# Moving pieces of a software-pipelined second layer to other slots

## What was changed

Of each batch, the second rotary tile goes from slot -12 to -3, behind the transposes of the single-head weights, and its latents from -11 to -2. The six rotary multiplications and additions become three instructions over twice the width, with a table (-sin, cos, sin). The ranking leaves the router's slot 34 for 36. Combining the first layer's experts, its activation and its gate come one slot earlier, its statistics stay in slot -20. The exponentials of the single-head softmax leave the slot of their scores (-5) for the next. Some scan projections go to other slots and banks. The single-head weights `p1` no longer lie in `q_kind` but in the tile that the gather of expert rows fills, so the gather now waits for the transposes of `p1`. The sin table's first copy holds the opposite sign, so the subtraction is an addition.

```diff
-        cos_q, sin_q = sb("cos_q", [P, L]), sb("sin_q", [P, L])
+        turn_q = sb("turn_q", [P, 3, L])
...
-                    for table, name, half in ((t["cos_q"], "cos", even), (t["sin_q"], "sin", odd)):
+                    for n, name, half in ((0, "sin", even), (1, "cos", even), (2, "sin", odd)):
                         rows = w[name][half, :].unsqueeze(1).to_broadcast([16, 4, L])
-                        sp.dma_start(table[low:low + 64, :], rows).then_inc(t["late_in"], 16)
+                        sp.dma_start(t["turn_q"][low:low + 64, n, :], rows).then_inc(t["late_in"], 16)
...
-    gather=-25, fetch=-23, combine=-22, silu0=-21, end0=-20, roots=-20, norm=-19, turn_xn=-18, scale=-18, turn_xr=-17,
-    key=-16, queries0=-15, rows0=-14, latents0=-13, values=-13, queries1=-12, latents1=-11,
-    qk1=-6, scores1=-5, turn1=-3, average1=0,
-    attention=29, squares=30, roots2=30, scale2=31, turn2=32, router=34, gates_a=38, gates_b=39, ups_a=39, ups_b=40, ups_c=41,
+    gather=-26, fetch=-23, combine=-23, silu0=-22, end0=-21, stats=-20, roots=-20, norm=-19, turn_xn=-18, scale=-18, turn_xr=-17,
+    key=-16, queries0=-15, rows0=-14, latents0=-13, values=-13,
+    qk1=-6, scores1=-5, exps1=-4, turn1=-3, queries1=-3, latents1=-2, average1=0,
+    attention=29, squares=30, roots2=30, scale2=31, turn2=32, router=34, rank=36, gates_a=38, gates_b=39, ups_a=39, ups_b=40, ups_c=41,
     turn_gates=41, gate_hidden=44, down=46, final=47, result=48)
 SCANNED, SCAN_START, SCAN_STRIDE = 3, -14, 4
 SCAN_PIECES = {
-    10: dict(fetch=(-16, None), bc=(-14, 6), store=(-13, None), dt=(-8, 5), log=(-6, None), make_dt=(-4, None), x=(-3, 7),
-             z=(10, 5), gate=(32, None), out=(34, 7)),
+    10: dict(fetch=(-16, None), bc=(-12, 6), store=(-11, None), dt=(-8, 5), log=(-6, None), make_dt=(-4, None), x=(-3, 7),
+             z=(3, 7), gate=(32, None), out=(37, 6)),
     18: dict(fetch=(-21, None), bc=(-15, 6), store=(-14, None), dt=(-15, 5), log=(-14, None), make_dt=(-4, None), x=(-1, 7),
-             z=(2, 5), gate=(32, None), out=(33, 7)),
-    2: dict(fetch=(-28, None), bc=(-23, 6), store=(-22, None), dt=(-6, 5), log=(-5, None), make_dt=(-4, None), x=(-1, 6),
+             z=(5, 7), gate=(32, None), out=(33, 7)),
+    2: dict(fetch=(-26, None), bc=(-23, 6), store=(-22, None), dt=(-23, 5), log=(-22, None), make_dt=(-4, None), x=(-1, 6),
             z=(1, 5), gate=(32, None), out=(33, 6)),
 }
...
-        expert_out = sb("expert_out", [P, 2, J, P])
+        p1 = sb("p1", [P, 2 * L + L // 2])
+        expert_out = p1[:, 0:2 * L].rearrange("p (k j d) -> p k j d", k=2, j=J)
...
-        p1 = q_kind
...
+        turn_banks, latent_banks = (7, 5, 6), (7, 6)
...
-                    mm(claim(7, s["lat_ready"], 2 * b + tile + 1), wq_kind[:, 2, tile, :], xr_t[:],
+                    mm(claim(latent_banks[tile], s["lat_ready"], 2 * b + tile + 1), wq_kind[:, 2, tile, :], xr_t[:],
...
-                    if (b := due(slot, "queries1")) is not None:
-                        queries(b, 1)
...
-                            to = claim(5 + g, s["pt_ready"], 3 * b + g + 1)
+                            to = claim(turn_banks[g], s["pt_ready"], 3 * b + g + 1)
...
+                    if (b := due(slot, "queries1")) is not None:
+                        queries(b, 1)
...
-                        if tile == 0:
-                            act.wait_ge(s["pt_psum"], 3 * b)
...
-                    if (b := due(slot, "router")) is not None:
+                    if (b := due(slot, "rank")) is not None:
...
-                    if (b := due(slot, "scores1")) is not None:
+                    if (b := due(slot, "exps1")) is not None:
                         act.wait_ge(s["max1_ready"], b + 1)
-                        act.wait_ge(q_in[1], 96 * (b + 1))
+                        if b == 0:
+                            act.wait_ge(s["grow_parts"], J)
+                        else:
+                            act.wait_ge(s["grow_ready"], b)
...
-                        if b == 1:
-                            pool.wait_ge(s["grow_parts"], J)
-                        elif b >= 2:
-                            pool.wait_ge(s["grow_ready"], b - 1)
+                        if b >= 1:
+                            pool.wait_ge(s["pt_psum"], 3 * b)
...
-                        if b >= 1:
-                            dve.wait_ge(s["pt_psum"], 3 * b)
-                    else:
-                        dve.wait_ge(s["rope_ready"], 4 * b + 2)
-                    v.tensor_tensor(q_kind[:, 0, :], bk(5), cos_q[:], ALU.mult)
-                    v.tensor_tensor(turned[:, 0, :], bk(6), sin_q[:], ALU.mult)
-                    v.tensor_tensor(q_kind[:, 1, :], bk(5), sin_q[:], ALU.mult)
-                    v.tensor_tensor(turned[:, 1, :], bk(6), cos_q[:], ALU.mult).then_inc(s["rope_used"], 1)
+                    elif b >= 2:
+                        dve.wait_ge(s["gates_ready"], b - 1)
+                    v.tensor_tensor(q_kind[:, 0:2, :], bk(5).unsqueeze(1).to_broadcast([P, 2, L]), turn_q[:, 1:3, :], ALU.mult)
+                    v.tensor_tensor(turned[:, :, :], bk(6).unsqueeze(1).to_broadcast([P, 2, L]), turn_q[:, 0:2, :], ALU.mult).then_inc(s["rope_used"], 1)
                     dve.wait_ge(s["rope_used"], 2 * b + tile + 1)
-                    v.tensor_tensor(q_kind[:, 0, :], q_kind[:, 0, :], turned[:, 0, :], ALU.subtract).then_inc(s["rope_ready"], 1)
-                    v.tensor_tensor(q_kind[:, 1, :], q_kind[:, 1, :], turned[:, 1, :], ALU.add).then_inc(s["rope_ready"], 1)
+                    v.tensor_tensor(q_kind[:, 0:2, :], q_kind[:, 0:2, :], turned[:, :, :], ALU.add).then_inc(s["rope_ready"], 2)
...
+                    if (b := due(slot, "stats")) is not None and b >= 1:
...
+                    if (b := due(slot, "rank")) is not None:
                         dve.wait_ge(s["logits_used"], b + 1)
```

More of the change, by code:

```diff
@@ L351, in route @@
         rstd = sb("r_rstd", [P, T])
-        prob, left = sb("r_prob", [P, T, E]), sb("r_left", [P, T, E])
+        early = t["scan"]["state"][:].rearrange("p a b -> p (a b)").rearrange("p (n i e) -> p n i e", n=4, i=T)
+        prob, left, firsts = early[:, 0], early[:, 1], early[:, 2:4]
         small = sb("r_small", [P, T, 4])
-        firsts, order = sb("r_firsts", [P, 2, T, E]), sb("r_order", [P, E])
+        order = sb("r_order", [P, E])
         picked = sb("picked", [P, T, E])
@@ L1007, in layer1 @@
 def layer1(nc, sems_of_stage, bk, bank, c, x, ys, out, t):
-    vaug, wvo, scan, cos_k, sin_k, cos_q, sin_q = (t[k] for k in "vaug wvo scan_of cos_k sin_k cos_q sin_q".split())
+    vaug, wvo, scan, cos_k, sin_k, turn_q = (t[k] for k in "vaug wvo scan_of cos_k sin_k turn_q".split())
     wq_kind, wk_kind, rec_d, gate_d, xnt_d = (t[k] for k in "wq_kind wk_kind rec_d gate_d xnt_d".split())
@@ L1301, in queries @@
                 def queries(b, tile):
-                    if b == 0:
-                        keep_clock(bk(3), 6 if tile == 0 else 8)
+                    if b == 0 and tile == 0:
+                        keep_clock(bk(3), 6)
                     pe.wait_ge(s["xrt_ready"], b + 1)
@@ L1482, in _ @@
                                     gi, col = {3: (0, 0), 2: (1, 0), 0: (1, 3 * P), 1: (2, 0)}[i]
-                                    last = tr(to[:, at + (i - kt) * P:at + (i - kt + 1) * P], p1[:, gi, col + kt * P:col + (kt + 1) * P], ident[:])
+                                    last = tr(to[:, at + (i - kt) * P:at + (i - kt + 1) * P], p1[:, gi * L + col + kt * P:gi * L + col + (kt + 1) * P], ident[:])
                             last.then_inc(s["pt_psum"], 1)
+                    if (b := due(slot, "queries1")) is not None:
+                        queries(b, 1)
                     if (b := due(slot, "average1")) is not None:
@@ L1537, in latents @@
                         act.wait_ge(q_in[before % 2], 96 * (before // 2 + 1))
-                        if tile == 0:
-                            act.wait_ge(s["pt_psum"], 3 * b)
-                    af(q_kind[:, 2, :], bk(7), ACT.Copy).then_inc(s["lat_ready"], 1)
+                    af(q_kind[:, 2, :], bk(latent_banks[tile]), ACT.Copy).then_inc(s["lat_ready"], 1)
                 def silus(b, first, last_n, banks):
@@ L1627, in _ @@
                                 n = (i + 1) * P
-                                last = af(p1[:, g, at:at + n], bk(5 + g)[:, at:at + n], ACT.Exp, bias=neg_max1[:, i:i + 1],
+                                last = af(p1[:, g * L + at:g * L + at + n], bk(5 + g)[:, at:at + n], ACT.Exp, bias=neg_max1[:, i:i + 1],
                                           accum_out=den1[:, i:i + 1])
@@ L1636, in _ @@
                             act.wait_ge(s["pt_psum"], 3 * b + g + 1)
-                            af(p1_t[:, g, 0:width], bk(5 + g)[:, 0:width], ACT.Copy).then_inc(s["pt_ready"], 1)
+                            af(p1_t[:, g, 0:width], bk(turn_banks[g])[:, 0:width], ACT.Copy).then_inc(s["pt_ready"], 1)
                     if (b := late(slot, "final")) is not None:
```

## The computation

```python
y_ssm = scan(A_bar * h + x_db, C)                          # layer 0, per batch
q = concat([q_nope, rope(q_rope)]); k = concat([kv, rope(k_rope)])
att = softmax(mask(q @ k.T / sqrt(64))) @ v                # 16 heads
probs = softmax(xf @ Wgate + expert_bias); topk_p, topk_i = top_k(probs, 2)
comb = sum(one_hot(topk_i) * topk_p / sum(topk_p))
routed = einsum(comb, experts(xf))
scores = softmax(mask((x @ WQ) @ (x @ WK).T / sqrt(128)))  # the other branch
out1 = scores @ (x @ WV)
```

## Where the time went without the edit

| | value |
|---|---|
| median of 3 runs | 1312.98 us |
| the profiled execution, its span | 1319.65 us, 1317.8 us |
| TensorE busy | 1109.0 us (84%) |
| VectorE busy | 976.8 us (74%) |
| ScalarE busy | 624.8 us (47%) |
| GpSimd busy | 301.2 us (23%) |
| chain that ended last | PE 30%, DVE 24%, issue 8%, ACT 7% |
| from 760 to 800 us | PE 34.26, DVE 38.75, ACT 18.25 us busy of 40 |
| from 800 to 840 us | PE 35.18, DVE 31.78, ACT 23.55 us busy of 40 |

### One profiled run, no edit

One profiled execution on the slowest core, in us unless ns is written; L12 is line 12 of the kernel. 1 busy time (PEld: TensorE's weight loads), 2 busy tenths in 40 slices (PEclk: granted clock), 3 DMA queues, 4 the chain that ended last, 5 costly groups with the idle time before them and its releaser, 6 DMA issues.

```text
span 1317.8 us, 19242 instructions
## 1 busy us (share of the span) xinstructions
PE 1109.0 (84%) x6765; PEld 686.5 (52%) x6765; DVE 976.8 (74%) x1514; ACT 624.8 (47%) x1111; POOL 301.2 (23%) x370
## 2 busy tenths in 40 slices
PE   6679989899778878888889888988987989898886
PEld 6467768688334335434544554543454455364353
DVE  6848878787378876888897898799879777553433
ACT  2656667565224434346336455553543633443421
POOL 2075545351303103200320320230032201000000
PEclk9689999999788788899999999988999989898798
DMA  7577767675363242253235325324323420310020
GB/s 200 164 236 246 228 214 217 200 216 149 106 128 97 73 113 82 91 107 97 90 97 119 126 71 116 106 99 103 108 97 97 107 49 18 57 50 16 12 50 8
DMA packets 91117, 150.24 MB, mean 114 GB/s; under 512 B 21032, under 2 KB 50032, under 8 KB 90960
## 3 DMA queue, kind: packets, MB, share of 16 engines
q1 hardware_dynamic: 67888, 72.33, 21.6%
q0 software_dynamic: 22976, 76.43, 18.8%
q10 hardware_dynamic: 160, 0.26, 0.2%
HBM read 124.33 MB, written 11.54 MB: 103 GB/s over the span
## 4 chain that ended last, share of the span: by engine, by line
PE 30%; DVE 24%; issue 8%; ACT 7%; DMA 3%; POOL 1%; SPq 0%; DVEq 0%; POOLq 0%; ACTq 0%
PE bank L1235 6%; DVE neg_max L1709 5%; PE bank L1264 3%; PE bank L1324 3%; DVE sc_state L298 3%; ACT probs L1519 2%; PE bank L1319 2%; PE bank L1283 2%; PE bank L1315 2%; PE bank L1243 2%; PE bank L1241 1%; ACT L1519 1%; DVE sc_y L315 1%; PE bank L1381 1%; PE bank L1306 1%
## 5 line engine op out<-in xcount | busy, mean ns | idle before, releaser
L1519 ACT ACTIVATE probs<-bank 128x1024 f32<-128x1024 f32 (+1 forms) x192 | 169.2, 881 | 323.2 <-PE bank L1241 242.3
L1709 DVE TENSOR_REDUCE neg_max<-bank 128x2 f32<-128x1024 f32 (+3 forms) x256 | 204.0, 818 | 110.9 <-PE bank L1241 86.5
L1235 PE MATMUL bank<-q_all,kk 49*128 49x512 f32 (+3 forms) x1024 | 207.2, 505 | 39.3 <-ACT probs L1519 32.8
L212 POOL DMA_DIRECT2D sc_bc_wide<-scan_bc x128 | 73.5, 575 | 470.4 <-DVE sc_ub L291 237.6
L1235 PEld LDWEIGHTS bank<-q_all,kk 49*128 49x128 f32 x1024 | 90.0, 201 | 148.5 <-issue 61.8
L779 PE MATMUL bank<-xcol,wst 128*128 128x256 f32 x624 | 150.6, 385 | 13.3 <-ACT sc_relu_dt L228 4.8
L1283 PE MATMUL bank<-kr,q_all 48*128 48x512 f32 (+3 forms) x512 | 113.5, 479 | 50.1 <-DVE neg_max L1709 48.6
L298 DVE TENSOR_TENSOR_SCAN sc_state<-sc_a,sc_ub 128x1024 f32<-128x1024 f32 x64 | 146.0, 2282 | 0.0
L900 POOL DMA_INDIRECT xrow<-sorted_in,token_of x78 | 102.7, 1317 | 134.8 <-PE bank L766 82.0
L779 PEld LDWEIGHTS bank<-xcol,wst 128*128 128x128 f32 x624 | 114.0, 193 | 27.5 <-ACT sc_relu_dt L228 5.1
L925 DVE SCALAR_TENSOR_TENSOR hid<-bank,wst,gel 128x256 f32<-128x256 f32 x156 | 67.4, 474 | 46.6 <-PE bank L779 28.4
(11 more groups left out here) (300 smaller groups left out, 1800.8 us busy)
## 6 DMA issues: line engine op xcount, KB each, us to landing
sc_bc_wide<-scan_bc POOLq DMA_DIRECT2D x128, 512.0 KB, 4.7
wst<-in_wexp SPq DMA_DIRECT2D x39, 512.0 KB, 3.7
q_all<-q_kind SPq DMA_DIRECT2D x94, 128.0 KB, 4.5
rec_wide<-head_recips SPq DMA_DIRECT2D x31, 256.0 KB
p_t<-gates_turned SPq DMA_DIRECT2D x14, 512.0 KB, 6.2
sorted_out<-xrow SPq DMA_DIRECT2D x7, 640.0 KB, 7.4
rows_all<-in_x SPq DMA_DIRECT2D x8, 256.0 KB, 4.3
sorted_in<-rows_all SPq DMA_DIRECT2D x8, 256.0 KB, 5.6
```

Of the source, the lines that this page charges most:

```text
L1235: mm(bank[1][:, par, at:at + n], kk[rows, b % 2, kt * P:(kt + 1) * P], q_all[rows, quad // 2 % 3, pair, kt * P:L].bitcast(F32), start=(at ...
L1519: af(probs[:, slot % RING, :, 0:width], bank[1][:, :, 0:width], ACT.Exp, scale=0.125).then_inc(s["p_ready"], 1)
L1709: last = v.tensor_reduce(neg_max[:, quad % 2, pr:4:2, i], bank[0][:, :, at:at + (i + 1) * P], AX, ALU.max, negate=True)
```

## Measured

Change in run time: +3.7%.

The changed kernel is slower: 1362.49 us median of 10 runs (1355.02 to 1368.05) beside 1313.74 us for the kernel before; the ratio is 1.0372, with a 95% interval of 1.0339 to 1.0405. The profiled execution took 1351.83 us, with a span of 1349.9 us. It is the quickest of the changed kernel, at a mean granted TensorE clock of 0.914; its other executions had 0.901 to 0.910. Every ratio in this text compares fast runs alone (17 of the 25 runs of the kernel before that stood beside the experiments, with a median of 1312.46 us), so it is not always the quotient of the medians beside it.

A forecast was written before the change was run, and what follows sets the result against it. Layer 1 had no single bound: VectorE and TensorE each set one part of the period. Terms -3.7 - 1.5 - 0.3 - 0.5 + 3.8 gave -2.2 us per period, -15 us over some seven; expected 1298 us, between 1275 and 1322.

The forecast's parts named there:

- the inventory of what moves: Layer 1, per period: TensorE and VectorE work leaving the VectorE part, 3.3 us of TensorE work added in the TensorE part.
- The strongest way to a slower kernel: Combining waits 4 us per period for the gather behind the transposes; time near 1327 us; slower by over 1%: 0.18.
- The moved tile, without its transfers: Second rotary tile: its old slot in the VectorE part loses about 3.7 us, the TensorE part gains 3.8 us.
- the waits for banks: In the TensorE part, projections wait about 0.5 us per period for banks that ScalarE must first copy out.
- The exponentials' new slot: Single-head softmax one slot later finds VectorE's maxima ready; TensorE's 1.46 us wait goes, giving back about 1.5 us per period.
- The wide rotary instructions: Three wide instructions at 1.21 us each, about 3.5 us, save some 0.3 us on the first rotary tile.
- The rest of the change: Ranking takes the rotary tile's place, thinned slots around it gain perhaps 0.5 us; wide instructions save some 0.3 us.

## Afterwards

### Why the prediction was wrong

**The main cause of the loss is the order of SyncE's DMA issues.** SyncE issues its transfers in program order and waits, at each, until the data is there: in batch 4 it stood 8.1 us at the first transfer of the rotary tile. Moving the second rotary tile from slot -12 to -3 also moved the six transfers of its rows and latents, directly ahead of the rows with the maxima of the next batch, without which that batch's first scores can't start. In batch 4 the maxima were written at 864.74 us. SyncE was held 0.4 us more by the rotary tile, needed 4.5 us to issue the six transfers and one of the scan, and issued the maxima's rows at 869.62 us. They landed at 876.61 us, with the last of the six (876.66 us), and TensorE stood idle for 5.59 us. The means over the eight batches, from the traces (landing is the last update of the transfers' semaphore); the last two columns are the changed kernel with these rows issued ahead of the rotary rows, and with them issued by ScalarE:

| the maxima's rows, us | before | changed | rows first | on ScalarE's queue |
|---|---|---|---|---|
| from written to the start of their issue | 0.03 | 4.97 | 0.03 | 0.03 |
| from there to landing | 2.89 | 6.80 | 2.70 | 3.68 |

So the rows come 8.9 us later than before: 5.0 us because they are issued late, and 3.9 us because they then take longer to land, behind 128 KB transfers. Over the run, the matmuls of the scores that wait for these rows are, in the kernel before and then in the changed one (us in total, times):

```profile
  PE bank L1235: 5.3, 3
```

```profile
  PE bank L1237: 42.7, 9
```

That is 42.7 us in 9 waits, against 5.3 us in 3; all but 0.2 and 2.0 us of it stand at a batch's first scores. With these rows issued ahead of the rotary rows, and nothing but that order altered, the kernel took 1304.12 us instead of 1362.49; with them on ScalarE's queue, 1306.69 us; with the rotary tile back in its old slots, 1301.32 us. So the order costs some 58 us and turns a gain of about 1% into a loss of 3.7%.

The direct waits are 42.7 of the 58 us. The profiled executions of the changed kernel and of the one with the rows first differ by 47.6 us (the changed kernel's was quicker than its other runs), of which 7.0 us lie ahead of batch 0's first exponential and 40.9 us in the 191 slots behind it. In five periods from batch 1 to batch 6, 588.9 us shrink to 558.3, and 23.5 us of that (4.7 us per period) are in the slot that ends with the first scores; TensorE's busy time for the same 3105 matmuls falls from 490.51 to 483.59 us, and the granted clock rises from 0.91 to 0.93. In batch 4 the granted clock fell to 0.50 at 873.0 us, inside the pause that the wait makes, and stayed there until 883.2 us: the matmuls behind the wait ran at TensorE's lower level, 1.2 instead of 2.4 GHz. So the wait costs more than its own length, some 7 us in these five periods by the busy time. How this divides over the whole kernel was not separated.

**The step that failed** is the inventory of what moves. The prediction listed the moved tile's matmuls, its VectorE instructions and its waits for banks, and priced the receiving slots by TensorE's and VectorE's idle time. It left out the queue that carries the tile's result away, and so put the transfers at nothing; the runs put their place in that queue at 58 us. The trace of the kernel before had what was needed: the maxima's rows were issued at 735.69 us, as soon as they were written (735.66 us), landed at 739.09 us, and the scores that need them began at 741.79 us. Six transfers ahead of them, of about 0.6 us issue each, take 3.6 us and do not fit in the 2.7 us between.

**The strongest way to a slower kernel, as the prediction named it, was another one:** that combining the experts' rows would wait for the later gather. In the changed kernel GpSimd did wait 25.3 us in all for the transposes, but after the first batch no instruction waited for the gathered rows. The kernel became slower by another road.

**The moved tile, without its transfers, was priced nearly right.** The prediction took 3.7 us out of the old slot, put 3.8 us into the new ones, and so expected nothing from the move alone. With the tile back in its old slots the kernel took 1301.32 us, against 1304.12 us with the tile moved and the rows in order, so the move is worth nothing. Between these two runs the old slots differ by 4.0 us per period and the new ones by 5.0. One term inside was too small: the waits for banks were put at 0.5 us, and in batch 4 of the changed kernel the projections waited 2.47 us for ScalarE's copies, which themselves waited 0.54 us for a VectorE product that reads the tile they overwrite.

**The exponentials' new slot was undersized.** The prediction took only TensorE's 1.46 us behind them. Putting them back in the slot of their scores, with the rotary tile in its old place, cost 23.3 us (1324.64 against 1301.32 us), 2.9 us for each of eight batches: the slot of the scores itself shrank from 7.17 to 4.34 us. ScalarE's wait of 4.12 us also held up the next slot's exponential, so the wait on TensorE's side was not the whole of it.

**The wide rotary instructions** took 1.22, 1.21 and 1.24 us, as priced by the scan's product of the same width at 1.21 us. But three of them, 3.7 us, are hardly shorter than the six that they replace: on the first tile, in batch 4, 3.67 us against 3.80, so 0.1 us where the prediction put 0.3.

**The rest of the change was taken for a small gain and is a loss.** With the rotary tile and the single-head exponentials both in their old slots, the other pieces (the ranking, the combining, the scan's projections, the gather behind the transposes, the wide instructions) left the kernel 1.2% slower than the kernel before, with an interval of 0.7 to 1.7%; the prediction had 0.8 us per period of gain in them. Which of them it is was not tried.

With the order repaired the gain is close to the forecast one (1304.12 us; 1298 was forecast), but that is luck: it does not come from where it was forecast, 2.2 us in each period. In batches 1 to 5 the period is 111.67 us, 111.96 before: slots 6, 7, 10, 12, 19 and 20 lose 10.9 us together, and slots 2 to 5, 13, 14, 21 and 22 grow by 11.5 us. Batch 0, 95.1 against 106.4 us, and the last 23 slots, 78.5 against 87.3 us, have the gain. Why the middle periods return to the same length was not tried.

The Trainium skill, in "DMA: Bandwidth & Descriptors", section "Queues, rings and completion order", says that on each DMA engine the descriptors of a queue are consumed in ring order. The traces agree as far as they go: in batch 0 the maxima's rows, issued until 412.63 us behind six rotary transfers, released the scores at 419.56 us, while before, issued until 408.61 us with nothing ahead, they released them at 409.78 us.

What the late issue alone, or the longer way to landing alone, would cost was not separated: both repairs end the first and nearly all of the second.

### What to carry to other kernels

A piece that moves takes its transfers along: list, for each queue, what the moved transfers will stand in front of, and whether the next thing in that queue is on the path that sets the time. On an engine that issues DMAs in program order, put the transfer that something waits for soon ahead of the ones that are needed late. When a reduction on one engine and its consumer on another share a slot, look at everything that stands behind the consumer in its engine's order: here separating them by one slot, at 23.3 us, was the only move whose gain a run shows.

### What was not expected of the hardware

A pause of TensorE of 2.7 to 10.8 us once per batch cost more than itself. In six of the eight batches the four matmuls right behind it took 1.87 to 2.08 us, in the other two (pauses of 2.73 and 3.05 us) 1.13 us; with the maxima's rows issued first they took 1.13 us in all batches but batch 0, where they took 2.08 us without such a pause. Two small transfers issued behind six large ones landed 6.8 us after the start of their issue in the mean, and after 2.9 us in the kernel before, where they had nothing ahead. Issuing two 4 KB transfers from ScalarE took it 1.63 us in a slot in which it has idle time, and cost the kernel nothing that the runs could show (1306.69 against 1304.12 us, with overlapping ranges).
